# Attention of a two-layer graph-attention and routed-expert kernel: residual additions moved to VectorE, a step less of lag in the second attention, its inverse deviations by logarithm and exponential on ScalarE

## The chip, the cores and the metric

The kernel runs as one program on one core of a Trainium2 chip. The metric is the device time of one execution in microseconds (us), and of several executions the median. The engines of the core are named as the profile names them: PE (TensorE, matrix products and transposes), DVE (VectorE), ACT (ScalarE), POOL (GpSimd) and SP (the queue that issues most transfers).

## What is computed

`x` holds 128 graphs of 128 nodes with 128 features, in float32. Four blocks follow each other, each added to its input:

```python
x = x + _L0_gnn_ref(_layernorm(x), adj, L0_gnn_W, L0_gnn_a)      # attention, 1 head
x = x + _L0_ffn_ref(_layernorm(x), ...)                          # 8 experts, 2 chosen per row, relu
x = x + _L1_gnn_ref(_layernorm(x), adj, L1_gnn_W, L1_gnn_a)      # attention, 4 heads
x = x + _L1_ffn_ref(_layernorm(x), ...)                          # 8 experts, 2 chosen per row, gelu

# attention: h = x W; e = leaky_relu(h a1 + (h a2)^T, 0.2); e = -9e15 where adj == 0
#            out = elu(softmax(e) h)
# layernorm: (x - mean) / sqrt(var + 1e-5)
```

## The kernel before

`X` keeps all rows of all graphs in the on-chip memory: 128 features and, behind them in each row, mean, variance (later inverse deviation, column `P + 1`), two expert weights and a row number. Each of the two layers (`l` = 0, 1) has an attention phase and an expert phase.

**Attention phase.** Four graphs are one group `q`; there are NQ = 32 groups, and the phase is a software pipeline with one group entering per step `t`. Each engine runs its own list of work in order, written by hand in its function `step(t, j, B)`, and the engines meet only by semaphores. An instruction that waits holds back all that is behind it on its engine. In layer 0 a step has one unit (4 graphs, one head), in layer 1 it has four units `u` = 0 to 3 (one graph with four heads each). A unit goes this way: PE scores, DVE maximum `nmx` (`maxima`), ACT `rel` (`rectify`), DVE `es` (`leaky`), ACT `ps` (`exps`), PE transpose, ACT `pT` (`copy_pT`), PE product with `h` (`mix`). In layer 1 `es` and `ps` of a unit come one place behind its maximum, so at place `u` the order on DVE is `es` of the unit before and then `nmx` of this one, and on ACT it is `rel` of this one and then `ps` of the one before.

When all heads of a group are mixed, DVE scales the product by the inverse row sums (`weigh`, `weigh_half` in two halves in layer 1, tile `hp`), ACT takes an exponential (`exp_less`, tile `ex`), DVE forms the elu plus one (`elu`, tile `mn`), and POOL adds it to the rows in `X` (`add_elu`, L429). Then comes the routing for the expert phase: PE transposes the new rows (`transposes2`), ACT copies (`copy_x2T`), PE takes the gate logits; DVE takes the statistics (`row_stats` with i = 1, `row_moments`), scales the logits by the inverse deviation (`take_logits`, tile `lg`), and chooses two experts and a slot for each row. This is done for two groups together, one batch in two steps: `first` and `second` in one, `ranks` on PE, `weights` and `place` in the next. POOL then scatters the rows of the batch to memory by 8 indirect transfers (L461), four in each of two steps.

**Normalization.** `row_stats` and `row_moments` on DVE also serve the group that enters. The power -1/2 of the variance is in layer 0 made on ACT (`log_of_variance`, L810, and `inverse_deviation`, L817), in layer 1 by DVE (`add_eps`, L952) and POOL (`deviations`, L414). In layer 1 the entering rows are then scaled on POOL (`scale_rows`, L422), which also splits the summands of the scores into three bf16 parts (`split_sums`, L436 to L444).

**Lags.** In layer 1 with step `t`: `exp_less` and `elu` of group t-5 (ACT at the end of place 2, DVE in place 3 behind `nmx`), `add_elu` of group t-6, `transposes2` and `logits` of group t-7, `take_logits` of group t-8. The phase ends 9 steps after the last group entered (7 in layer 0). After it the table of tiles is made, the last scatter has to land, and the expert phase runs 155 tiles of 128 rows, with PE nearly always busy.

Of the kernel before, what the change touches and what calls it, by code (L numbers as in the profile page):

```python
# [34 lines left out]
P = 128  # L35
# [17 lines left out]
def build_program(nc, x, adj, gnn_w, gnn_a, gate_w, gate_b, w1, b1, w2, b2, consts, out):  # L53
# [20 lines left out]
    with ExitStack() as ctx:  # L74
# [33 lines left out]
        neghalf = sb("neghalf", [P, 2, QG])  # L108
# [86 lines left out]
        stats_done, moments, eps_added, rstd = sem("stats_done"), sem("moments"), sem("eps_added"), sem("rstd")  # L195
# [176 lines left out]
        def _(pool):  # L372
# [11 lines left out]
            pool.memset(neghalf[:, :, :], -0.5)  # L384
# [23 lines left out]
            def deviations(l, t):  # L408

                n = l * MOMENTS + t + 2  # L410
                groups = of_step(l, t)
                var = moment(groups, P + 1, P + 2)
                pool.wait_ge(eps_added, t + 2)
                pool.tensor_tensor(var, var, neghalf[:, 0:len(groups), :], ALU.pow).then_inc(rstd, 1)  # L414
                pool.wait_ge(rstd, n)

            def scale_rows(q):

                n = NQ + q + 1
                wait(pool, xT_done, n - 2)  # L420
                rows = X[:, QG * q:QG * q + QG, :]
                pool.tensor_tensor(xn[q % 2][:, :, :], rows[:, :, 0:P], each(rows[:, :, P + 1], P),  # L422
                                   ALU.mult).then_inc(xn_ready, 1)

            def add_elu(l, q):

                rows = X[:, QG * q:QG * q + QG, 0:P]
                pool.wait_ge(elu_done, l * NQ + q + 1)
                pool.tensor_tensor(rows, rows, mn[q % 2][:, :].rearrange("p (g d) -> p g d", g=QG),  # L429
                                   ALU.add).then_inc(resid_done, 1)  # L430
# [15 lines left out]
            for l in range(2):  # L446
                for t in range(-1, NQ + 8 + 2 * l):
                    q = t - 4 - 2 * l
                    if 0 <= q < NQ:
                        add_elu(l, q)  # L450
# [4 lines left out]
                    if l and of_step(l, t):  # L455
                        deviations(l, t)
                    b, part = divmod(t - 8 - 2 * l, BQ)
# [32 lines left out]
        def _(pe):  # L490
# [21 lines left out]
            for l in range(2):  # L512
# [3 lines left out]
                def transposes(t, j):  # L516
                    if not there(t, 1, NQ):
                        return
                    if there(t, 6 + l, NQ):
                        pe.wait_ge(x2T_copied, l * NQ + t - 5 - l)  # L520
                    elif l:
                        wait(pe, sums_copied, t - 1)
# [98 lines left out]
                def logits(t):  # L621
                    if not there(t, 5 + 2 * l, NQ):
                        return
                    q = t - 5 - 2 * l
                    wait(pe, lg_done, l * NQ + q)
                    placed = l * NR + min(max((t - 8 - 2 * l) // BQ + 1, 0), NR)
# [7 lines left out]
                def ranks(t):  # L634

                    b, exists = batch(t, 8 + 2 * l)
# [5 lines left out]
                    pe.wait_ge(lg_done, l * NQ + min(t - 5 - 2 * l, NQ))  # L642
# [36 lines left out]
                attention_steps(pe, step, 7 + 2 * l)  # L679
# [45 lines left out]
        def _(act):  # L725
# [11 lines left out]
            for l in range(2):  # L737
# [67 lines left out]
                def log_of_variance(t):  # L805
                    groups = of_step(l, t)
                    if l == 0 and groups:
                        var = moment(groups, P + 1, P + 2)
                        act.wait_ge(moments, t + 2)
                        act.activation(var, var, ACT.Ln, bias=eps_col[:, :]).then_inc(logged, 1)  # L810

                def inverse_deviation(t):
                    groups = of_step(l, t)
                    if l == 0 and groups:
                        var = moment(groups, P + 1, P + 2)
                        act.wait_ge(logged, t + 2)
                        act.activation(var, var, ACT.Exp, scale=-0.5).then_inc(rstd, 1)  # L817

                def copy_x2T(t):
                    if there(t, 5 + 2 * l, NQ):  # L820
                        q = t - 5 - 2 * l
# [3 lines left out]
                def exp_logits(t):  # L825
                    b, exists = batch(t, 8 + 2 * l)
# [4 lines left out]
                def step(t, j, B):  # L831
# [12 lines left out]
                    else:  # L844
                        late = later(l, t, j, B)
                        for u in range(4):
                            rectify(t, j, u)
                            exps(t, j, u)
                            copy_pT(t, j, u)
# [5 lines left out]
                            elif u == 2:  # L855
                                exp_less(*late[0:2])
                            else:
# [5 lines left out]
                attention_steps(act, step, 7 + 2 * l)  # L863
# [22 lines left out]
        def _(dve):  # L886
# [29 lines left out]
            for l in range(2):  # L916
# [27 lines left out]
                def add_eps(t):  # L944

                    groups = of_step(l, t)
                    if not groups:
                        return
                    n = l * MOMENTS + t + 2
                    var = moment(groups, P + 1, P + 2)  # L950
                    dve.wait_ge(moments, n)
                    dve.tensor_scalar(var, var, EPS, None, ALU.add).then_inc(eps_added, 1)  # L952

# [63 lines left out]
                def elu(t, j):  # L1017
# [5 lines left out]
                    wait(dve, resid_done, l * NQ + t - 5)  # L1023
# [13 lines left out]
                def first(t, n):  # L1037

                    b, exists = batch(t, 7 + 2 * l)
# [26 lines left out]
                def second(t, n):  # L1066

                    b, exists = batch(t, 7 + 2 * l)
# [22 lines left out]
                def weights(t, n):  # L1091

                    b, exists = batch(t, 8 + 2 * l)
# [21 lines left out]
                def place(t, n):  # L1115

                    b, exists = batch(t, 8 + 2 * l)
# [24 lines left out]
                def step(t, j, B):  # L1142
                    if l == 0:
# [28 lines left out]
                        second(t, 1)  # L1172
                        weights(t, 3)
# [3 lines left out]
                    else:  # L1177
                        late = later(l, t, j, B)
                        for u in range(4):
# [15 lines left out]
                            else:  # L1195
                                second(t, 1)
                                weights(t, 3)
                            maxima(t, j, u)
# [5 lines left out]
                            elif u == 2:  # L1204
                                weigh_half(t - 4, 0)
                                first(t, 7)
# [143 lines left out]
```

## Time and profile before

| | |
|---|---|
| median of 3 runs | 1412.7 us (1405.93 to 1414.82) |
| profiled execution | 1417.33 us, of which the span of the trace is 1415.5 us |
| mean granted PE clock | 0.927 of full |
| busy, whole span | PE 1238.0, PE weight load 1146.5, DVE 1221.2, ACT 975.5, POOL 824.4 us |
| attention of layer 0, its steps | about 28 to 305 us |
| experts of layer 0 | about 324 to 636 us |
| attention of layer 1, its steps | about 645 to 1088 us |
| experts of layer 1 | about 1108 us to the end |

Times are counted from the start of the span. "Start to start" is the distance between the starts of two instructions of one engine; since the end of one overlaps with the start of the next by 0.07 to 0.12 us, it is shorter than the duration that a row gives. "Busy" counts the whole duration, also when an instruction is held up after it started. The granted clock is given as a share of the full 2.4 GHz, so 0.5 is 1.2 GHz.

### The profile page before, as it was taken

The numbers are of one execution on the slowest core, as the hardware profiler recorded it, in microseconds if no ns is written. First come the engines' busy times: TensorE is split into PE (matmuls) and PEld (weight loads), VectorE is DVE, ScalarE is ACT, GpSimd is POOL, SyncE is SP. The second block draws the span as 40 slices with busy tenths as digits, with TensorE's granted clock in tenths as the row PEclk, the third lists the DMA queues.
The fourth block names the chain that finished last, engine by engine and source line by source line (L and its number), as shares of the span: only waits on it lengthen the run. The fifth ranks groups of instructions, "written<-read, shape, count | busy, mean of one in ns | idle before, by whom it ended". The sixth has DMA issues, their size and how long they took to land. (4 is left out here: it accounts for less than half of the span.)

```text
span 1415.5 us, 37499 instructions
## 1 busy us (share of the span) xinstructions
PE 1238.0 (87%) x10370; PEld 1146.5 (81%) x10418; DVE 1221.2 (86%) x4839; ACT 975.5 (69%) x3172; POOL 824.4 (58%) x864
## 2 busy tenths in 40 slices
PE   4888888825999999986999999999983699999997
PEld 3777777725999999985888788887882699999997
DVE  2799999957999999975899889999975599999997
ACT  3887778603666666655988888888960366666665
POOL 0156666676555555554548767877766355555554
PEclk9999999856999999997999899999975799999999
DMA  6911111111222222219200000000001122222221
GB/s 186 189 33 32 33 36 34 38 45 37 73 68 67 73 67 72 65 37 252 63 1 25 25 17 25 25 23 23 23 26 37 50 65 66 73 68 70 72 71 34
DMA packets 114407, 82.03 MB, mean 58 GB/s; under 512 B 23239, under 2 KB 105691, under 8 KB 114208
## 3 DMA queue, kind: packets, MB, share of 16 engines
q1 hardware_dynamic: 96096, 45.38, 13.2%
q0 software_dynamic: 18112, 34.27, 7.3%
q8 instruction: 92, 1.51, 0.5%
q14 instruction: 107, 0.88, 0.2%
HBM read 43.44 MB, written 39.66 MB: 59 GB/s over the span
## 5 line engine op out<-in xcount | busy, mean ns | idle before, releaser
L879 ACT ACTIVATE hh<-bank,wst 128x128 f32<-128x128 f32 x1240 | 353.7, 368 | 185.6 <-PE bank L706 185.6
L706 PE MATMUL bank<-xsT,wst 128*128 128x128 f32 x2480 | 331.6, 278 | 0.0
L718 PE MATMUL bank<-experts,hh 128*128 x2480 | 329.5, 276 | 1.1 <-ACT hh L879 1.1
L461 POOL DMA_INDIRECT rows_by_pair<-X,idx_rows x256 | 251.1, 981 | 98.3 <-issue 70.6
L706 PEld LDWEIGHTS bank<-xsT,wst 128*128 128x128 f32 x2480 | 305.4, 194 | 0.0
L718 PEld LDWEIGHTS bank<-experts,hh 128*128 128x128 f32 x2480 | 303.7, 193 | 1.4 <-issue 1.4
L483 POOL DMA_INDIRECT out_dram<-yo,xs x155 | 160.8, 1037 | 146.2 <-issue 80.7
L483 POOL DMA_INDIRECT between_blocks<-yo,xs x155 | 162.2, 1046 | 137.4 <-DVE yo L1301 73.3
L780 ACT ACTIVATE ps<-es,negm 128x128 f32<-128x128 f32 x512 | 164.0, 407 | 0.0
L1281 DVE COPY wst<-experts 128x258 f32 x620 | 155.5, 293 | 0.6
L1278 DVE TENSOR_SCALAR xsn<-xs 128x128 f32<-128x128 f32 x310 | 111.2, 359 | 49.6 <-DMA xs<-rows_by_pair 31.2
L429 POOL TENSOR_TENSOR X<-X,mn 128x512 f32<-128x512 f32 x64 | 76.1, 1189 | 114.8 <-DVE mn L1024 114.2
L605 PE MATMUL bank<-hs,pT 128*128 128x33 f32 x1024 | 135.5, 278 | 0.0
L873 ACT ACTIVATE xsT<-bank 128x128 f32<-128x128 f32 x310 | 90.8, 293 | 62.4 <-PE bank L700 62.3
L960 DVE TENSOR_REDUCE nmx<-bank 128x4 f32<-128x512 f32 x160 | 108.3, 677 | 26.7 <-PE bank L562 17.9
L605 PEld LDWEIGHTS bank<-hs,pT 128*128 128x128 f32 x1024 | 129.8, 199 | 0.6 <-issue 0.6
L1293 DVE SCALAR_TENSOR_TENSOR ya<-bank,xs,xb 128x128 f32<-128x128 f32 x310 | 107.6, 347 | 20.7 <-PE bank L718 6.2
L767 ACT ACTIVATE rel<-bank 128x512 f32<-128x512 f32 x160 | 96.6, 604 | 41.0 <-DVE nmx L960 40.7
L700 PE MATMUL bank<-ident,xsn 128*128 128x128 f32 x310 | 86.2, 278 | 42.9 <-DVE xsn L1278 42.7
L929 DVE BATCH_NORM_STATS2 st<-X 128x6 f32<-128x128 f32 x512 | 110.1, 276 | 14.7 <-POOL X L429 8.8
L978 DVE SCALAR_TENSOR_TENSOR es<-bank,rel 128x512 f32<-128x512 f32 x160 | 109.3, 683 | 15.1 <-ACT rel L767 14.8
L582 PE MATMUL bank<-ident,ps 128*128 128x128 f32 x640 | 104.0, 287 | 12.5 <-ACT ps L777 9.3
(150 smaller groups left out, 2410.1 us busy)
## 6 DMA issues: line engine op xcount, KB each, us to landing
xs<-rows_by_pair SPq DMA_DIRECT2D x310, 66.5 KB
X<-in_x_dram SPq DMA_DIRECT2D x32, 256.0 KB, 4.0
X<-between_blocks SPq DMA_DIRECT2D x32, 256.0 KB, 4.0
experts<-in_L_ffn_W_dram SPq DMA_DIRECT2D x32, 128.0 KB, 2.6
rows_by_pair<-X,idx_rows POOLq DMA_INDIRECT x256, 2.3
between_blocks<-yo,xs POOLq DMA_INDIRECT x155
out_dram<-yo,xs POOLq DMA_INDIRECT x155
rows_by_pair<-no_row SPq DMA_DIRECT2D x1, 1862.0 KB, 15.3
```

Of the source, the lines that this page charges most:

```text
L461: pool.indirect_dma_start(rows_dram, bass.IndirectOffsetOnAxis(ap=idx_rows[l][:, n:n + 1], axis=0), X[:, n, :], None).then_inc(scattered, 16)
L483: pool.indirect_dma_start(result, bass.IndirectOffsetOnAxis(ap=xs[j][:, ROW - 1:ROW].bitcast(U32), axis=0), yo[j % 4][:, :], None, bounds_ ...
L605: mm = pe.matmul(O_[u // 2][:, c:c + hs + 1], p_i, hs1[ph][:, u * H + i, :], start=True, stop=True)
L706: mm = pe.matmul(HH_[k][:, c * P:(c + 1) * P], wst[k][:, c // 2, (c % 2) * P:(c % 2 + 1) * P], xsT[k % 2][:, :], start=True, stop=True)
L718: mm = pe.matmul(y, hh[k % 2][:, 2 * e + c, :], w2_c.rearrange("p a d -> p (a d)"), start=(c == 0), stop=(c == 1))
L780: ins = act.activation(p_i, e_i, ACT.Exp, bias=negm[u][:, i:i + 1])
L879: ins = act.activation(hh[k % 2][:, c, :], HH_[k][:, c * P:(c + 1) * P], func, bias=wst[k][:, c // 2, HID + c % 2:HID + c % 2 + 1])
L929: ins = dve.bn_stats(st[t % RQ][:, i, g, :], graph(q, g, 0, P))
L960: dve.tensor_reduce(nmx[k][:, :], E_[k][:, :].rearrange("p (b c) -> p b c", b=4), AX_X, ALU.max, negate=True).then_inc(max_done, 1)
L978: dve.scalar_tensor_tensor(es[k][:, :], E_[k][:, :], ALPHA, rel[k][:, :], ALU.mult, ALU.add).then_inc(e_done, 1)
L1278: dve.tensor_scalar(xsn[j % 4][:, :], xs[j][:, 0:P], xs[j][:, P:P + 1], xs[j][:, P + 1:P + 2], ALU.subtract, ALU.mult).then_inc(xsn_done, 1)
L1281: copied = dve.tensor_copy(wst[j % 4][:, e, :], experts[:, bass.ds(pair[e], 1), 0:SECOND].rearrange("p a c -> p (a c)"))
```

## The change

In both layers the addition of the elu to the rows leaves POOL (`add_elu` goes) and becomes `residual` on DVE. In layer 0 it also subtracts one, so `b2_all` is lowered by one in place of two. In layer 0 the new rows come behind `second(t, 1)`, and `place(t, 0)` and `place(t, 1)` move a place back in the step. In layer 1 `exp_less` moves from place 2 to place 1 (ahead of `rel` of place 2), `elu` from place 3 (behind `nmx`) to place 2 (behind `weigh_half`), and `residual` stands in place 3 ahead of `nmx`. All that follows it, from `transposes2` to the scatter, is one step earlier, so the phase has 8 steps of tail and not 9. The inverse deviations of layer 1 are made on ACT at place 3, the logarithm between `rel` and `ps`, the exponential between `ps` and `pT`; `add_eps` and `deviations` go. POOL's `scale_rows` now waits for `rstd` of the step before.

```diff
-            def deviations(l, t):
...
-                pool.wait_ge(eps_added, t + 2)
-                pool.tensor_tensor(var, var, neghalf[:, 0:len(groups), :], ALU.pow).then_inc(rstd, 1)
...
             def scale_rows(q):
 
                 n = NQ + q + 1
+                pool.wait_ge(rstd, MOMENTS + q + 1)
...
-            def add_elu(l, q):
...
-                for t in range(-1, NQ + 8 + 2 * l):
-                    q = t - 4 - 2 * l
-                    if 0 <= q < NQ:
-                        add_elu(l, q)
+                for t in range(-1, NQ + 8 + l):
...
                 def transposes2(t):
-                    if not there(t, 5 + 2 * l, NQ):
-                        return
-                    q = t - 5 - 2 * l
+                    if not there(t, 5 + l, NQ):
+                        return
+                    q = t - 5 - l
...
                         for u in range(4):
                             rectify(t, j, u)
+                            if u == 3:
+                                log_of_variance(t)
                             exps(t, j, u)
+                            if u == 3:
+                                inverse_deviation(t)
                             copy_pT(t, j, u)
...
                             elif u == 1:
                                 copy_xT(t, j)
-                            elif u == 2:
                                 exp_less(*late[0:2])
...
+                def residual(t, j):
+
+                    if not there(t, 4, NQ):
+                        return
+                    rows, more = xcols(t - 4, 0, P), mn[j % 2][:, :].rearrange("p (g d) -> p g d", g=QG)
+                    dve.wait_ge(elu_done, l * NQ + t - 3)
+                    if l:
+                        ins = dve.tensor_tensor(rows, rows, more, ALU.add)
+                    else:
+                        ins = dve.scalar_tensor_tensor(rows, more, -1.0, rows, ALU.add, ALU.add)
+                    ins.then_inc(resid_done, 1)
...
                 def take_logits(t):
-                    if not there(t, 6 + 2 * l, NQ):
-                        return
-                    q = t - 6 - 2 * l
+                    if not there(t, 6 + l, NQ):
+                        return
+                    q = t - 6 - l
                     dve.wait_ge(logits_done, l * NQ + q + 1)
                     dve.wait_ge(rstd, l * MOMENTS + q + 7 + l)
...
                         negated_leaky_max(t, j, 0)
-                        place(t, 0)
                         row_stats(t, 1)
                         first(t, 1)
-                        place(t, 1)
+                        place(t, 0)
                         row_stats(t, 0)
                         first(t, 2)
+                        place(t, 1)
```

The order of DVE at place 2 and 3 of a placing step of layer 1, from `es` of place 2 to `nmx` of place 3. Before:

```order
L978 SCALAR_TENSOR_TENSOR es<-bank,rel 128x512
L1100 TENSOR_REDUCE den<-EX 128x8
L960 TENSOR_REDUCE nmx<-bank 128x4
L1013 TENSOR_TENSOR hp<-bank,rinv 128x256
L1105 RECIPROCAL den<-den 128x8
```

and, after the statistics and moments of that place:

```order
L952 TENSOR_SCALAR X<-X 128x2x4
L969 SCALAR_TENSOR_TENSOR negm<-nmx 128x4
L978 SCALAR_TENSOR_TENSOR es<-bank,rel 128x512
L1111 TENSOR_TENSOR X<-num,den 128x8x2
L960 TENSOR_REDUCE nmx<-bank 128x4
L1024 SCALAR_TENSOR_TENSOR mn<-ex,hp 128x512
L1139 TENSOR_SCALAR idx_rows<-slotf 128x8
L1033 TENSOR_TENSOR lg<-bank,X 128x32
```

Of the changed kernel, the whole stretch, to `lg` of the next step:

```order
L949 SCALAR_TENSOR_TENSOR es<-bank,rel 128x512
L1082 TENSOR_REDUCE den<-EX 128x8
L931 TENSOR_REDUCE nmx<-bank 128x4
L984 TENSOR_TENSOR hp<-bank,rinv 128x256
L994 SCALAR_TENSOR_TENSOR mn<-ex,hp 128x512
L1087 RECIPROCAL den<-den 128x8
```

and, again after the statistics of that place, from its moments on:

```order
L922 BN_AGGR X<-st 128x2 x8
L940 SCALAR_TENSOR_TENSOR negm<-nmx 128x4
L949 SCALAR_TENSOR_TENSOR es<-bank,rel 128x512
L1093 TENSOR_TENSOR X<-num,den 128x8x2
L1004 TENSOR_TENSOR X<-X,mn 128x4x128
L931 TENSOR_REDUCE nmx<-bank 128x4
L1121 TENSOR_SCALAR idx_rows<-slotf 128x8
L1015 TENSOR_TENSOR lg<-bank,X 128x32
```

The elu (`mn`) moved from behind `nmx` of place 3 to behind `hp` of place 2, the addition of epsilon (L952) is gone, and the residual (L1004) stands ahead of `nmx` of place 3.

The order of ACT from place 1 to the first row of the next step, layer 1. Before:

```order
L743 ACTIVATE xnT<-bank 128x512
L767 ACTIVATE rel<-bank 128x512
L780 ACTIVATE ps<-es,negm 128x128 x4
L788 ACTIVATE pT<-bank 128x512
L794 ACTIVATE ex<-hp,minus_one 128x512
L767 ACTIVATE rel<-bank 128x512
L780 ACTIVATE ps<-es,negm 128x128 x4
L788 ACTIVATE pT<-bank 128x512
L749 ACTIVATE sumsT<-bank 128x128
L757 ACTIVATE hs<-bank 128x16x32
L767 ACTIVATE rel<-bank 128x512
```

Of the changed kernel:

```order
L721 ACTIVATE xnT<-bank 128x512
L772 ACTIVATE ex<-hp,minus_one 128x512
L745 ACTIVATE rel<-bank 128x512
L758 ACTIVATE ps<-es,negm 128x128 x4
L766 ACTIVATE pT<-bank 128x512
L745 ACTIVATE rel<-bank 128x512
L788 ACTIVATE X<-X,eps_col 128x2x4
L758 ACTIVATE ps<-es,negm 128x128 x4
L795 ACTIVATE X<-X 128x2x4
L766 ACTIVATE pT<-bank 128x512
L727 ACTIVATE sumsT<-bank 128x128
L735 ACTIVATE hs<-bank 128x16x32
```

`ex` moved from behind `pT` of place 2 to behind `xnT` of place 1, and the logarithm and the exponential stand around `ps` of place 3.

## Rows read from the trace of the kernel before

**Rows 1.** Windows, layer 1: length; busy PE, PEld, DVE, ACT, POOL; clock; DMA share, GB/s.

```profile
740.00:1034.00 294.00, 275.56 (x2449) 239.40 (x2482) 274.82 (x1058) 254.86 (x678) 224.65 (x252) 0.97 0.07 23
```

**Rows 2.** Waits view, 740 to 1034 us: total us, times, longest.

```profile
ACT rel L767 <- DVE nmx L960: 31.5, 45, 1.8
...
DVE es L978 <- ACT rel L767: 6.5, 14, 0.7
```

**Rows 3.** Timeline of ACT, first and last of 30 `ex`: start, duration.

```profile
681.35 0.73 ACT L794 ACTIVATE ex<-hp,minus_one 128x512 f32<-128x512 f32 x1
...
1046.02 0.71 ACT L794 ACTIVATE ex<-hp,minus_one 128x512 f32<-128x512 f32 x1
```

**Rows 4.** Timeline of DVE, layer 1, a placing step and into the next.

```profile
894.56 0.41 DVE L1013 TENSOR_TENSOR hp<-bank,rinv 128x256 f32<-128x256 f32 x1
...
898.28 0.68 DVE L960 TENSOR_REDUCE nmx<-bank 128x4 f32<-128x512 f32 x1
...
899.55 0.18 DVE L1033 TENSOR_TENSOR lg<-bank,X 128x32 f32<-128x32 f32 x1
...
900.53 0.68 DVE L960 TENSOR_REDUCE nmx<-bank 128x4 f32<-128x512 f32 x1
```

**Rows 5.** Timeline of ACT, the same steps, from `rel` of place 3.

```profile
899.00 0.60 ACT L767 ACTIVATE rel<-bank 128x512 f32<-128x512 f32 x1 [1.04 <-DVE nmx L960]
899.49 1.27 ACT L780 ACTIVATE ps<-es,negm 128x128 f32<-128x128 f32 x4
...
901.77 0.60 ACT L767 ACTIVATE rel<-bank 128x512 f32<-128x512 f32 x1
...
904.37 0.62 ACT L767 ACTIVATE rel<-bank 128x512 f32<-128x512 f32 x1
```

**Rows 6.** Timeline of ACT, layer 0: logarithm and exponential of the variance.

```profile
154.97 0.30 ACT L810 ACTIVATE X<-X,eps_col 128x8 f32<-128x8 f32 x1
...
155.65 0.22 ACT L817 ACTIVATE X<-X 128x8 f32<-128x8 f32 x1
```

**Rows 7.** Timeline of all engines, layer 0, around POOL's addition.

```profile
155.63 0.68 DVE L1024 SCALAR_TENSOR_TENSOR mn<-ex,hp 128x512 f32<-128x512 f32 x1
...
156.23 0.17 DVE L1108 TENSOR_TENSOR num<-is_first,EX 128x16 f32<-128x16 f32 x1
156.40 1.17 POOL L429 TENSOR_TENSOR X<-X,mn 128x512 f32<-128x512 f32 x1 [2.94 <-DVE mn L1024]
...
156.43 1.18 DVE L1111 TENSOR_TENSOR X<-num,den 128x16 f32<-128x16 f32 x1
```

**Rows 8.** Timeline of DVE, end of layer 0: the same operation, POOL not adding.

```profile
295.72 0.18 DVE L1111 TENSOR_TENSOR X<-num,den 128x16 f32<-128x16 f32 x1
```

**Rows 9.** Groups by line, DVE, 85 to 268 us: busy, mean ns | idle before.

```profile
L1111 DVE TENSOR_TENSOR X<-num,den 128x16 f32<-128x16 f32 x11 | 13.0, 1179 | 0.4
L1077 DVE TENSOR_TENSOR eq<-eq,cst 128x64 f32<-128x64 f32 x11 | 12.9, 1177 | 0.4
L1124 DVE TENSOR_TENSOR slm<-bank,base 128x224 f32<-128x224 f32 x12 | 4.7, 391 | 5.4 <-PE bank L645 5.4
```

**Rows 10.** Waits view, 85 to 268 us: total us, times, longest.

```profile
PE bank L643 <- DVE lg L1033: 3.2, 7, 0.5
...
ACT ps L777 <- DVE es L978: 1.9, 6, 0.3
```

**Rows 11.** Timeline of PE, layer 1: one of its longer idle times.

```profile
863.00 0.39 PE L557 MATMUL bank<-maskneg,identb 128*128 128x512 bf16 x1 [1.51 <-DVE es L978]
```

**Rows 12.** Windows view, the same stretch, columns as in the first group.

```profile
860.00:870.00 10.00, 8.43 (x67) 7.61 (x67) 8.54 (x29) 8.53 (x24) 8.51 (x11) 0.83 0.09 29
```

**Rows 13.** Timeline of POOL, end of layer 1: first and last of 32 scatters.

```profile
1049.19 1.08 POOL L461 DMA_INDIRECT rows_by_pair<-X,idx_rows  x1 [1.70 <-DVE idx_rows L1139]
...
1103.59 0.96 POOL L461 DMA_INDIRECT rows_by_pair<-X,idx_rows  x1 [0.30 <-issue]
```

**Rows 14.** Timeline of DVE, end of layer 1: its wait for POOL's addition.

```profile
1073.71 0.87 DVE L929 BATCH_NORM_STATS2 st<-X 128x6 f32<-128x128 f32 x4 [4.77 <-POOL X L429]
```

More of the change, by code:

```diff
@@ L194, in build_program @@
         x_in = [sem(f"x_in{j}") for j in range(RQ)]
-        stats_done, moments, eps_added, rstd = sem("stats_done"), sem("moments"), sem("eps_added"), sem("rstd")
+        stats_done, moments, rstd = sem("stats_done"), sem("moments"), sem("rstd")
         logged = sem("logged")
@@ L454, in _ @@
                         scale_rows(t)
-                    if l and of_step(l, t):
-                        deviations(l, t)
-                    b, part = divmod(t - 8 - 2 * l, BQ)
+                    b, part = divmod(t - 8 - l, BQ)
                     if 0 <= b < NR:
@@ L518, in transposes @@
                         return
-                    if there(t, 6 + l, NQ):
-                        pe.wait_ge(x2T_copied, l * NQ + t - 5 - l)
+                    if there(t, 6, NQ):
+                        pe.wait_ge(x2T_copied, l * NQ + t - 5)
                     elif l:
@@ L621, in logits @@
                 def logits(t):
-                    if not there(t, 5 + 2 * l, NQ):
+                    if not there(t, 5 + l, NQ):
                         return
-                    q = t - 5 - 2 * l
+                    q = t - 5 - l
                     wait(pe, lg_done, l * NQ + q)
-                    placed = l * NR + min(max((t - 8 - 2 * l) // BQ + 1, 0), NR)
+                    placed = l * NR + min(max((t - 8 - l) // BQ + 1, 0), NR)
                     wait(pe, placing, (placed - 1) * PLACE_LINKS + 2)
@@ L678, in _ @@
                     pe.wait_ge(consts_pool, 12)
-                attention_steps(pe, step, 7 + 2 * l)
+                attention_steps(pe, step, 7 + l)
                 pe.wait_ge(tvals_done, l + 1)
@@ L806, in log_of_variance @@
                     groups = of_step(l, t)
-                    if l == 0 and groups:
+                    if groups:
                         var = moment(groups, P + 1, P + 2)
-                        act.wait_ge(moments, t + 2)
+                        act.wait_ge(moments, l * MOMENTS + t + 2)
                         act.activation(var, var, ACT.Ln, bias=eps_col[:, :]).then_inc(logged, 1)
@@ L813, in inverse_deviation @@
                     groups = of_step(l, t)
-                    if l == 0 and groups:
+                    if groups:
                         var = moment(groups, P + 1, P + 2)
-                        act.wait_ge(logged, t + 2)
+                        act.wait_ge(logged, l * MOMENTS + t + 2)
                         act.activation(var, var, ACT.Exp, scale=-0.5).then_inc(rstd, 1)
                 def copy_x2T(t):
-                    if there(t, 5 + 2 * l, NQ):
-                        q = t - 5 - 2 * l
+                    if there(t, 5 + l, NQ):
+                        q = t - 5 - l
                         act.wait_ge(x2T_done, l * NQ + q + 1)
@@ L862, in _ @@
                 inverse_deviation(-1)
-                attention_steps(act, step, 7 + 2 * l)
+                attention_steps(act, step, 7 + l)
                 if l:
@@ L942, in row_moments @@
                     ins.then_inc(moments, 1)
-                def add_eps(t):
-                    groups = of_step(l, t)
-                    if not groups:
-                        return
[L949 to L952, printed above, removed]
                 def maxima(t, j, u0):
@@ L1172, in step @@
                         second(t, 1)
+                        residual(t, j)
                         weights(t, 3)
@@ L1197, in step @@
                                 weights(t, 3)
+                                residual(*late[0:2])
                             maxima(t, j, u)
@@ L1205, in step @@
                                 weigh_half(t - 4, 0)
+                                elu(*late[0:2])
                                 first(t, 7)
@@ L1210, in step @@
                                 second(t, 2)
-                                elu(*late[0:2])
                                 second(t, 3)
@@ L1235, in _ @@
                 row_moments(-1)
-                if l:
-                    add_eps(-1)
-                attention_steps(dve, step, 7 + 2 * l)
+                attention_steps(dve, step, 7 + l)
                 link = linker(plan, l * PLAN_LINKS, PLAN_LINKS)
```

30 lines of the change are left out of this document (9 added, 21 removed).

## The prediction

> **What bounds the kernel now.** I read the page first, by its slices, then the windows of each stage, then the waits and timelines of the two attention phases. The two expert phases hold about 620 of the 1415 us, PE is nearly always busy there, and the change touches nothing in them but a constant. What can move is the two attentions.
>
> In the attention of layer 1 no engine is the bound by its sum: of 294 us PE is busy 275.6, DVE 274.8, ACT 254.9 [rows 1]. The steps are bound by a chain that goes to and fro. ACT waits 31.5 us for DVE's maximum (its `rel` at place 3), and in the same stretch DVE waits 6.5 us for ACT's `rel` [rows 2]. The reader is to see a cycle of two parts. At places 2 and 3 DVE has the long work (statistics, moments, routing) and ACT stands idle. From `nmx` of place 3 to `es` of place 2 in the next step ACT has the long work, and DVE just keeps up. The step takes (1046.02 - 681.35) / 29 = 12.57 us [rows 3].
>
> In the attention of layer 0 DVE is the bound. It waits there only for the ranks, 5.4 us in 12 steps [rows 9]. And each of its steps holds an instruction on two small operands in the on-chip memory that takes 1.18 us, beside 0.18 us without POOL at work [rows 8, 9]. It starts 0.03 us after POOL's addition starts and ends with it [rows 7]. So POOL's addition costs DVE about 1.0 us a step.
>
> **Layer 0, part by part.** `residual` reads and writes what `elu` does in size, 512 columns of float32 from the on-chip memory; `elu` holds DVE 0.60 us from start to start [rows 7]. I take 0.60; no row shows this operation on DVE, so I bound it by 0.3 (half of it) and 0.68, its duration. Gone is the hold-up of 1.0 us. The wait for the ranks, 0.45 us in each second step, is now covered by the statistics that were put ahead of it. DVE thus saves 1.0 - 0.6 + 0.45/2 = 0.6 us a step. But PE and ACT run a loop of their own beside it, and wait for DVE directly only 3.2 and 1.9 us in these 23 steps [rows 10], so it may not follow all the way. The gain lies between 5 us (those waits) and 14 us (23 x 0.6); I take 9. At the end of the phase POOL has three additions less between its scatters and DVE three hold-ups less: 3 us more. If the cover of 0.86 us statistics were not enough, the 0.45 would come back, 5 us.
>
> The Trainium skill (page "Perfetto Trace Analysis", section "Optimizing Scalar/DVE Operations") advises to take work off a saturated DVE, to ScalarE or even GpSimd, with the reserve that DVE and GpSimd share a read port so that it might not help between these two. The first half of that advice speaks against this change: 64 additions more on DVE would be 64 x 0.60 = 38 us. The reserve is what the row above shows, since the addition on POOL costs DVE 1.0 us and here only 0.6.
>
> **Layer 1, part by part.** I walk one cycle, from the start of `nmx` at place 3 to the same point a step later, with the starts of rows 4 and 5.
>
> First, the inverse deviation. `lg` of the next step follows `nmx` after 899.55 - 898.28 = 1.27 us [rows 4]. Its wait on `rstd` was for a value two steps old. With one step less of lag it is for the value that ACT makes in this very place: `rel` starts 0.72 after `nmx`, then 0.49 for `rel`, the logarithm (0.2 to 0.3), four `ps` (1.2), and the exponential with its whole 0.22 [rows 4 to 6]. That gives 2.9 us. So DVE stands 1.6 us longer ahead of `lg`, and behind it are queued the reciprocal, `es` and `nmx` of place 0, for which ACT waits. From `lg` to that `nmx` it is 0.98, and 0.72 more to ACT's `rel` of place 0 [rows 4, 5]: 2.9 + 1.7 = 4.6. ACT itself would be there at 0.72 + 2.77 + 0.35 = 3.84 [rows 5], the 0.35 being the two new instructions. The later one counts: 4.6, in place of 3.5 before.
>
> Second, the elu. ACT does place 0 in 2.60 us (`rel`, `ps`, `pT`, a copy) [rows 5], and place 1 has the same four. Then now comes `ex`, 0.72 [rows 3]: it ends at 4.6 + 2.6 + 2.6 + 0.75 = 10.55. On DVE `elu` waits for it directly behind `hp`. DVE's own arrival: `es` of place 2 needs `rel` of place 1, which ends at about 7.8; `es`, a small one, `nmx` and `hp` take 0.6 + 0.1 + 0.6 + 0.35, so DVE stands there at 9.5 and waits about 1 us. Queued behind `elu` are the statistics, the moments, `es` and `nmx` of place 3, and for that ACT and PE wait.
>
> Third, what follows on DVE: `elu` 0.6, the work from `hp` to `nmx`, 898.28 - 894.56 - 0.35 = 3.37 [rows 4], less 0.1 for the addition of epsilon, more 0.6 for `residual`. The next `nmx` starts at 10.55 + 0.6 + 3.87 = 15.0 us. The choosing steps lack a few small ones; I take 14.8 for the mean. In the first two of the 29 intervals there is no routing and no `lg`, 1.4 us less each. Sum: 29 x 14.8 - 2.8 = 426 against 365 [rows 3], **+62 us**. The removed hold-ups of DVE by POOL's addition are already in it, since they fall where DVE now waits anyway.
>
> **PE's clock.** PE waited 1.51 us at 863 for DVE's `es`, and in the window around it the granted clock is 0.83, which is 3.4 us of 10 at 1.2 GHz [rows 11, 12]. The same `es` of place 0 now comes 1.6 us later in each step, so PE idles near 3 us there, and I expect a stretch at the lower level in most steps. Most of it hides, as PE has 275.6 / 294 x 12.57 = 11.8 us of work [rows 1, 3] in 14.8. I take 0.3 us a step, 8 us; the bounds are 0 and 2 us a step.
>
> The Trainium skill (page "TensorE: Matmul & The Clock Gate", section "HAM oscillation — how this bites in real kernels") tells of a kernel whose waits made the clock fall again in every pass of its loop. By that rule each step here would fall, and where PE then becomes the bound it is the third rival below.
>
> **End of layer 1.** The last 32 scatters take 55 us from 1049.19 to 1104.55 [rows 13], 32 x 1.26 = 40 of them POOL's issuing. The rest are waits for DVE and POOL's own additions and powers, with DVE waiting for POOL up to 4.8 us in turn [rows 14]. With the batches a step earlier 8 of the 32 are issued ahead of the last scores, 10 us, and the mutual waits shrink. Between 8 and 17; I take **-13**.
>
> **Sum.** -9 - 3 + 62 + 8 - 13 = +45 us. The profiled execution took 1417.3 us, the median is 4.6 less. 1417.3 + 45 = 1462 of its kind, or **1458 us** against the median of 1412.7.
>
> **The rivals.**
> - *The waits are covered (faster).* If ACT ran ahead of DVE by 1.6 us at place 0 and 1 us at place 2, neither wait would show, and the saved hold-ups would. Then the step of layer 1 stays at 12.5 or falls to 12.2: -9 - 3 - 13 - 5 = 1383 us. For it: ACT has 39 us of slack in 294 [rows 1]. Against it: that slack lies at place 3, where it waits for `nmx`, and both waits begin from there. It decides from where ACT is ahead by the whole 1.6.
> - *Only one wait bites (no change to speak of).* If `lg` alone is hidden, the step is 15.0 - 0.75 - some 0.3 that I counted too high, 13.9: 29 x 13.9 - 365 = +38, with -25 elsewhere and nothing for the clock: 1426 us.
> - *PE becomes the bound (slower still).* If the lower clock holds for 6 us and more of each step, PE needs 11.8 + 3 us and its transposes for ACT come late: step about 16.5, 29 x 16.5 - 365 = +113, less 25: 1500 us.
> - *`residual` is held up in turn.* POOL's splits and scaling still run, and an operation of two inputs was held up to the end of POOL's instruction [rows 7]. At 0.6 us a step (half of POOL's addition) it is 29 x 0.6 = 17 us: 1475, inside the range. The Trainium skill has it as a rule (page "SBUF — State Buffer", section "SBUF: two separate sides"): such an operation and a GpSimd instruction exclude each other for the whole of one.
>
> **How the numbers follow.** Forecast (with the last rival) 0.67, only one wait 0.13, PE the bound 0.12, waits covered 0.08. The range 1425 to 1495 leaves out the covered case and most of the third. Under 1% (14 us) a measurement of this kernel can't tell from no change. Faster by over 1% is the covered case, 0.07; within 1% takes most of the one-wait case, 0.11; slower has the rest, 0.82.
>
> **What would show it.** Layer 1: `lg` waits near 1.6 us a step for ACT's exponential, `mn` near 1 us for `ex`, the distance of two `ex` near 15 us. Layer 0: small operations of 0.2 us where 1.18 stood, and steps 0.4 us shorter. The last scatter of layer 1 within 45 us of the last `nmx`. Wrong it would be if `mn` starts right behind `hp`, or if the stretch from layer 1's first `ex` grows by less than 35 us.

## The result: slower by 3.8%, and the profile after

The changed kernel takes 1464.64 us (median of 4 runs, 1462.84 to 1467.09), the kernel before beside it 1411.48 us. The ratio is 1.038, 95% interval 1.034 to 1.042. The forecast was 1458 us with a range from 1425 to 1495, and "slower" had 0.82.

The span grew from 1415.5 to 1461.0 us, by 45.5 us. It can be split with the `ex` instructions of ACT and the last scatter of layer 1, as [rows 3] and [rows 13] do before. ACT's timeline of the changed kernel, the first and the last `ex` of layer 0, and the first and the 30th of layer 1:

```profile
42.08 0.72 ACT L772 ACTIVATE ex<-hp,minus_one 128x512 f32<-128x512 f32 x1
...
268.74 0.72 ACT L772 ACTIVATE ex<-hp,minus_one 128x512 f32<-128x512 f32 x1 [2.75 <-DVE hp L963]
...
660.22 0.77 ACT L772 ACTIVATE ex<-hp,minus_one 128x512 f32<-128x512 f32 x1
...
1098.96 0.72 ACT L772 ACTIVATE ex<-hp,minus_one 128x512 f32<-128x512 f32 x1
```

POOL's timeline at the end of layer 1, a scatter that waits long, and the last one:

```profile
1116.05 0.96 POOL L439 DMA_INDIRECT rows_by_pair<-X,idx_rows  x1 [15.67 <-DVE idx_rows L1121]
...
1149.33 0.96 POOL L439 DMA_INDIRECT rows_by_pair<-X,idx_rows  x1 [0.30 <-issue]
```

And of the kernel before, the same first and last `ex` of layer 0:

```profile
41.88 0.72 ACT L794 ACTIVATE ex<-hp,minus_one 128x512 f32<-128x512 f32 x1
...
285.62 0.72 ACT L794 ACTIVATE ex<-hp,minus_one 128x512 f32<-128x512 f32 x1 [2.10 <-DVE hp L992]
```

| stretch, us | before | after | change | forecast |
|---|---|---|---|---|
| start to first `ex` of layer 1 | 681.35 | 660.22 | -21.1 | -12 |
| 29 intervals of layer 1 | 364.67 | 438.74 | +74.1 | +62 and +8 for the clock |
| from there to the end of the last scatter | 58.53 | 51.33 | -7.2 | -13 |
| rest (experts of layer 1) | 310.95 | 310.71 | -0.2 | 0 |
| span | 1415.5 | 1461.0 | +45.5 | +45 |

The sum came out as forecast because two misses cancel: up to the first `ex` of layer 1 the gain is 9 us larger, and layer 1 lost 10 us more (4 in its steps, 6 at its end). Not all of the 9 us belong to the change. From the last scatter of layer 0 to the first `ex` of layer 1, where the code is the same, it is 361.7 us before and 359.4 after, and in the runs below it lies between 360.0 and 363.3. The medians lie 53 us apart and not 45.5, since the profiled execution of before was 5.9 us above its median and that of after 1.8 us below.

**Layer 1.** The waits view of the changed kernel, 745 to 1084 us (total us, times, longest), answers to [rows 2]:

```profile
ACT rel L745 <- DVE nmx L931: 65.5, 43, 2.8
...
PE bank L535 <- DVE es L949: 44.6, 23, 3.0
DVE lg L1015 <- ACT X L795: 34.8, 22, 2.1
DVE mn L994 <- ACT ex L772: 24.2, 22, 1.9
```

Both new waits are there once in every step: `lg` waits 34.8 / 22 = 1.58 us for ACT's exponential of the variance, `mn` 24.2 / 22 = 1.10 us for `ex`. In the kernel before, `mn` waited for `ex` 0.4 us in all over 294 us, and `lg` for no exponential. The first two lines are their followers: ACT's wait for the maximum has doubled, from 31.5 us in 294 to 65.5 in 339, and PE waits for `es` up to 3.0 us. One cycle on DVE, to be laid beside [rows 4] (`mn` of place 2, residual and `nmx` of place 3, `lg` and `nmx` of place 0):

```profile
963.47 0.69 DVE L994 SCALAR_TENSOR_TENSOR mn<-ex,hp 128x512 f32<-128x512 f32 x1 [0.99 <-ACT ex L772]
...
967.05 0.69 DVE L1004 TENSOR_TENSOR X<-X,mn 128x512 f32<-128x512 f32 x1
967.66 0.68 DVE L931 TENSOR_REDUCE nmx<-bank 128x4 f32<-128x512 f32 x1
...
970.54 0.19 DVE L1015 TENSOR_TENSOR lg<-bank,X 128x32 f32<-128x32 f32 x1 [2.12 <-ACT X L795]
...
971.52 0.68 DVE L931 TENSOR_REDUCE nmx<-bank 128x4 f32<-128x512 f32 x1
```

And on ACT, to be laid beside [rows 5]:

```profile
962.71 0.73 ACT L772 ACTIVATE ex<-hp,minus_one 128x512 f32<-128x512 f32 x1
...
968.37 0.60 ACT L745 ACTIVATE rel<-bank 128x512 f32<-128x512 f32 x1 [2.81 <-DVE nmx L931]
968.87 0.30 ACT L788 ACTIVATE X<-X,eps_col 128x8 f32<-128x8 f32 x1
969.07 1.26 ACT L758 ACTIVATE ps<-es,negm 128x128 f32<-128x128 f32 x4
970.23 0.20 ACT L795 ACTIVATE X<-X 128x8 f32<-128x8 f32 x1
...
972.24 0.60 ACT L745 ACTIVATE rel<-bank 128x512 f32<-128x512 f32 x1 [0.68 <-DVE nmx L931]
```

The reader is to follow 967.66 (`nmx`), 968.37 (`rel`), 970.23 to 970.43 (the exponential), 970.54 (`lg`), 971.52 (`nmx` of place 0), 972.24 (its `rel`). From `nmx` to `lg` it is 2.88 us, where it was 1.27 [rows 4]. The logarithm and the exponential cost ACT 0.3 us, but the exponential comes behind four `ps`, and DVE's whole queue stands behind `lg`. ACT itself loses 0.68 us again, waiting for the `nmx` that waited for it. The residual holds DVE 0.61 us from start to start (967.05 to 967.66).

**PE's clock.** Windows of the changed kernel, layer 1, as [rows 1], and three windows of 10 us:

```profile
745.00:1085.00 340.00, 295.37 (x2408) 256.93 (x2406) 264.62 (x1020) 254.82 (x697) 153.37 (x196) 0.88 0.06 19
```

```profile
960.00:970.00 10.00, 8.81 (x84) 7.61 (x83) 7.08 (x30) 7.19 (x22) 1.04 (x1) 1.00 0.00 0
970.00:980.00 10.00, 8.23 (x77) 6.97 (x77) 8.80 (x32) 9.28 (x27) 8.24 (x10) 1.00 0.12 37
980.00:990.00 10.00, 7.20 (x55) 6.33 (x55) 8.32 (x34) 6.97 (x21) 4.98 (x7) 0.84 0.07 22
```

The granted clock fell from 0.97 to 0.88 while PE had the same work in more time. PE's timeline shows the level in one operation, four transposes of the same form: 0.60 us at 2.4 GHz (granted clock 1.00 in that stretch) and 1.06 us at 1.2 GHz (0.50):

```profile
971.53 0.39 PE L535 MATMUL bank<-maskneg,identb 128*128 128x512 bf16 x1 [2.71 <-DVE es L949]
972.64 0.60 PE L596 MATMUL bank<-ident,X 128*128 128x128 f32 x4
...
986.12 0.39 PE L535 MATMUL bank<-maskneg,identb 128*128 128x512 bf16 x1 [2.80 <-DVE es L949]
987.62 1.06 PE L596 MATMUL bank<-ident,X 128*128 128x128 f32 x4
```

**Layer 0.** Groups by line, DVE, 85 to 268 us of the changed kernel, against [rows 9]:

```profile
L1106 DVE TENSOR_TENSOR slm<-bank,base 128x224 f32<-128x224 f32 x12 | 4.5, 373 | 0.0
...
L1059 DVE TENSOR_TENSOR eq<-eq,cst 128x64 f32<-128x64 f32 x12 | 2.7, 224 | 0.4
...
L1093 DVE TENSOR_TENSOR X<-num,den 128x16 f32<-128x16 f32 x13 | 2.2, 171 | 0.0
```

The two operations that took 1177 and 1179 ns, one in each kind of step, now take 224 and 171 ns, and the wait for the ranks (5.4 us) is gone. A step takes (268.74 - 42.08) / 31 = 7.31 us, where it took (285.62 - 41.88) / 31 = 7.86. The gain lies in the 23 intervals from the fifth `ex` to the 28th: 190.4 us before, 174.0 after, 0.71 us each. The first four intervals are as before, the last four gained 0.7 us in all.

### The profile page after: what moved, and what is told of

Same layout as the page of the kernel before. It is cut to its first block and busy times, and to the rows that moved or that the text cites. A ratio compares the mean times of both kernels' runs of the same rounds, so it can differ in the third digit from the quotient of the medians.

```text
span 1461.0 us, 37477 instructions
## 1 busy us (share of the span) xinstructions
PE 1260.9 (86%) x10418; PEld 1164.6 (80%) x10418; DVE 1206.2 (83%) x4864; ACT 991.4 (68%) x3250; POOL 693.6 (47%) x760
## 5 line engine op out<-in xcount | busy, mean ns | idle before, releaser
L1259 DVE TENSOR_SCALAR xsn<-xs 128x128 f32<-128x128 f32 x310 | 110.9, 358 | 49.4 <-DMA xs<-rows_by_pair 30.6
L583 PE MATMUL bank<-hs,pT 128*128 128x33 f32 x1024 | 144.4, 289 | 0.0
L583 PEld LDWEIGHTS bank<-hs,pT 128*128 128x128 f32 x1024 | 139.6, 211 | 0.4 <-issue 0.4
L535 PE MATMUL bank<-maskneg,identb 128*128 128x512 bf16 x160 | 65.3, 408 | 62.5 <-DVE es L949 62.5
L949 DVE SCALAR_TENSOR_TENSOR es<-bank,rel 128x512 f32<-128x512 f32 x160 | 109.3, 683 | 11.8 <-ACT rel L745 10.0
L560 PE MATMUL bank<-ident,ps 128*128 128x128 f32 x640 | 109.7, 298 | 9.3 <-ACT ps L755 4.6
```

Source lines behind the costliest of these rows:

```text
L560: mm = pe.transpose(PT_[:, i * P:(i + 1) * P], ps[k][:, i * P:(i + 1) * P], ident[:, :])
L583: mm = pe.matmul(O_[u // 2][:, c:c + hs + 1], p_i, hs1[ph][:, u * H + i, :], start=True, stop=True)
L949: dve.scalar_tensor_tensor(es[k][:, :], E_[k][:, :], ALPHA, rel[k][:, :], ALU.mult, ALU.add).then_inc(e_done, 1)
L1259: dve.tensor_scalar(xsn[j % 4][:, :], xs[j][:, 0:P], xs[j][:, P:P + 1], xs[j][:, P + 1:P + 2], ALU.subtract, ALU.mult).then_inc(xsn_done, 1)
```

## Experiments

The theory: in layer 1 two waits for ACT make the loss, `lg` for the exponential of the variance and `mn` for `ex`, each in a loop between DVE and ACT that nothing covers; in layer 0 the gain is the hold-up that POOL's addition gave DVE. The first four runs change only where an instruction stands in layer 1. They were timed beside the kernel before (1413.73 us, median of 7); the last three beside 1412.04 us (7).

### The exponential ahead of `ps`

```diff
                             if u == 3:
                                 log_of_variance(t)
-                            exps(t, j, u)
-                            if u == 3:
                                 inverse_deviation(t)
+                            exps(t, j, u)
```

> The changed kernel with one edit: at place 3 of layer 1 ACT makes the exponential of the variance directly behind the logarithm, ahead of ps. Theory of the two waits: rstd is there 1.2 us earlier, lg waits some 0.5 us a step in place of 1.6, ACT then starts rel of place 0 by its own work, the step falls by 0.75 us, and over 27 steps the time falls by 20 us to 1445. Rival (the step is set by DVE's added 0.6 us and by PE at the lower clock, and the wait of lg only fills a gap): no change, 1460 to 1470.

Measured: 1435.7 us (ratio 1.015, 1.011 to 1.019), 29 us under the changed kernel, where I had expected 20. Its waits, 745 to 1040 us:

```profile
ACT rel L745 <- DVE nmx L930: 54.7, 21, 2.8
...
DVE mn L993 <- ACT ex L772: 24.2, 20, 1.9
...
DVE lg L1014 <- ACT X L795: 12.1, 11, 1.1
```

`lg` now waits in each second step only, 0.6 us in the mean of the 20 steps and no longer 1.6. From its first `ex` to its 30th the step fell from 15.13 to (1072.72 - 662.25) / 29 = 14.15 us: one microsecond less of wait, a step one microsecond shorter. The wait of `mn` stayed. The rival of no change (1460 to 1470) falls.

### `ex` at the end of place 0

```diff
                                 copy_x2T(t)
                                 exp_logits(t)
+                                exp_less(*late[0:2])
                             elif u == 1:
                                 copy_xT(t, j)
-                                exp_less(*late[0:2])
```

> The changed kernel with one edit: ex of layer 1 is made at the end of place 0 on ACT in place of place 1. Theory of the two waits: mn finds ex ready and its wait of 1.04 us goes, but ACT reaches rel of place 1, which es of place 2 needs, 0.6 us later; net 0.45 us a step, 12 us less, 1453. Rival (what costs is that elu stands ahead of nmx of place 3, not its wait for ex): ex earlier brings nothing and delays rel, 0.6 us x 29 more, 1482.

Measured: 1440.15 us (ratio 1.020, 1.017 to 1.023), 24 us under the changed kernel, twice what I expected. Its waits, 745 to 1040 us:

```profile
DVE lg L1015 <- ACT X L795: 30.6, 18, 2.1
...
DVE es L949 <- ACT rel L745: 13.9, 20, 1.0
```

`mn` waits for `ex` no more. Part of the wait came back one instruction earlier: `ex` now delays `rel` of place 1, and `es` waits for that. I had counted 0.6 us for that return. It was 13.9 us in 295, 0.7 us a step, but the step still fell by 0.94, to (1072.15 - 660.61) / 29 = 14.19 us. The granted clock from the first `ex` to the 30th is 0.93 here and 0.94 in the run before this one, against 0.89 in the changed kernel. So both steps gave back clock, too; how much of either gain that is, no run separates. The rival of 1482 us, that only elu's place ahead of `nmx` costs, falls: moving `ex` alone brought 24 us.

### `ex`, elu and residual behind the maximum

`ex` goes back to the end of place 2, and elu and residual stand behind `nmx` of place 3. The lag stays a step shorter.

```diff
                                 weigh_half(t - 4, 0)
-                                elu(*late[0:2])
                                 first(t, 7)
...
                                 weights(t, 3)
-                                residual(*late[0:2])
                             maxima(t, j, u)
...
                                 second(t, 2)
+                                elu(*late[0:2])
                                 second(t, 3)
                                 place(t, 4)
+                                residual(*late[0:2])
```

> The changed kernel with ex of layer 1 back at place 2 on ACT, and elu and residual both behind nmx of place 3 on DVE, residual last of the step. Lag and inverse deviation stay as changed. Theory of the two waits: no wait for ex (1.04 us), and 1.2 us of DVE work move from ahead of nmx to where DVE waits 1.6 us for the exponential of the variance anyway; step 12.6 in place of 15.1, 70 us less, 1395. Rival (the lower clock of PE or the added 0.6 us set the step): at most the wait goes, 1435.

Measured: 1382.32 us (ratio 0.979, 0.976 to 0.982). These displacements together take 82 us from the changed kernel, and the kernel ends 31 us under the one before; what `ex`, elu and residual bring singly is not separated. Its waits, 745 to 1010 us:

```profile
ACT rel L745 <- DVE nmx L932: 21.9, 42, 0.8
...
DVE lg L1016 <- ACT X L795: 8.7, 10, 0.9
```

The wait of `mn` is gone. That of `lg` fell from 1.6 us a step to 0.4, though the exponential stayed behind `ps`: elu and residual are now 1.2 us of useful work between `nmx` and `lg`. The step is (1019.93 - 661.61) / 29 = 12.36 us, and the granted clock 1.00. Of the 2.77 us by which it is shorter, the two waits are 1.1 + 1.2 = 2.3; the clock rose beside it from 0.89 to 1.00, and its share is not separated.

### The exponential ahead of `ps`, with elu and residual behind the maximum

The edits of the first and of the third run together.

> The edits of the first and third kernel of this call together: exponential of the variance ahead of ps, elu and residual behind nmx. Theory: step 11.8 to 12.2 in layer 1, where PE's own work of 11.8 us a step becomes the bound; 10 to 20 us below the third kernel, 1375 to 1385, which is below the kernel before the change. Rival: the gains don't add, since DVE is now late behind nmx by 2.4 us of elu, residual and the second choice; then within 5 us of the third kernel.

Measured: 1374.19 us (ratio 0.973, 0.970 to 0.976). The step is (1014.30 - 662.39) / 29 = 12.13 us. It is faster than both kernels. Neither wait is left: DVE's longest in 745 to 1000 us is now the one for `rel`.

```profile
DVE es L949 <- ACT rel L745: 8.4, 23, 0.5
```

DVE's timeline from `nmx` of place 3 to that of place 0:

```profile
955.96 0.68 DVE L931 TENSOR_REDUCE nmx<-bank 128x4 f32<-128x512 f32 x1
956.56 0.68 DVE L994 SCALAR_TENSOR_TENSOR mn<-ex,hp 128x512 f32<-128x512 f32 x1
957.16 0.16 DVE L1121 TENSOR_SCALAR idx_rows<-slotf 128x8 uint32<-128x8 f32 x1
957.27 0.69 DVE L1004 TENSOR_TENSOR X<-X,mn 128x512 f32<-128x512 f32 x1
957.88 0.18 DVE L1015 TENSOR_TENSOR lg<-bank,X 128x32 f32<-128x32 f32 x1
...
958.86 0.68 DVE L931 TENSOR_REDUCE nmx<-bank 128x4 f32<-128x512 f32 x1
```

From `nmx` to `lg` it is 1.92 us, all of it work, and the next `nmx` starts 2.90 us after the first, against 3.86 in the changed kernel.

### Layer 0's part alone

The kernel before, with `residual` on DVE and the new order of places in layer 0 only:

```diff
-                    if 0 <= q < NQ:
+                    if l and 0 <= q < NQ:
                         add_elu(l, q)
...
                         second(t, 1)
+                        residual(t, j)
                         weights(t, 3)
```

> The kernel before, with layer 0's part of the change alone: residual on VectorE, the new rows behind second, place(t, 0) and place(t, 1) a place back; layer 1 is as before. My theory: the traces of before and after put layer 0's share at 21 us (the first `ex` of layer 1 starts at 660.2 us in place of 681.4), and it doesn't depend on layer 1: 1412 - 21 = 1391 us. The rival, that the two profiled executions differ there for another reason (a clock that happened to be higher in one), gives the 12 us of my forecast or less: 1400 to 1412 us.

Measured: 1387.93 us (ratio 0.985, 0.980 to 0.989), 24 us under before; the rival of 12 us or less falls. In its profile, whose span is 29.0 us under that of before, layer 0 gave 19.1 us (the first `ex` of layer 1 starts at 662.22). The other 10 us came in layer 1, whose code is that of before: 29 intervals in 1016.89 - 662.22 = 354.67 us against 364.67. ACT's timeline of the kernel before shows single long steps in its layer 1, as 15.1 and 14.1 us here:

```profile
776.04 0.71 ACT L794 ACTIVATE ex<-hp,minus_one 128x512 f32<-128x512 f32 x1
...
791.18 0.71 ACT L794 ACTIVATE ex<-hp,minus_one 128x512 f32<-128x512 f32 x1
...
803.60 0.71 ACT L794 ACTIVATE ex<-hp,minus_one 128x512 f32<-128x512 f32 x1
...
817.68 0.73 ACT L794 ACTIVATE ex<-hp,minus_one 128x512 f32<-128x512 f32 x1
```

It has four of them (15.14, 14.08, 15.05 and 14.09 us, at a granted clock of 0.77, 0.88, 0.77 and 0.88), this experiment one (13.52 us at 0.87); the others, from the fourth on, took 11.5 to 13.0 us at 1.00, but for the 29th of the kernel before (12.60 us at 0.73, here 11.50 at 1.00). The first long step, as a window and with the wait of PE in it:

```profile
776.04:791.18 15.14, 13.76 (x98) 12.25 (x99) 13.05 (x54) 11.34 (x31) 11.10 (x13) 0.77 0.05 18
```

```profile
780.53 0.39 PE L557 MATMUL bank<-maskneg,identb 128*128 128x512 bf16 x1 [1.28 <-DVE es L978]
```

The same step in this experiment, and below it the whole of layer 1:

```profile
760.67 0.39 PE L557 MATMUL bank<-maskneg,identb 128*128 128x512 bf16 x1 [1.27 <-DVE es L978]
```

```profile
756.19:768.73 12.54, 11.27 (x111) 9.86 (x110) 12.33 (x48) 11.09 (x31) 10.36 (x12) 1.00 0.06 22
662.00:1017.00 355.00, 336.32 (x3088) 289.41 (x3088) 336.10 (x1288) 318.20 (x851) 259.30 (x291) 1.00 0.07 21
```

So 10 us of layer 1 go with a few steps in which the clock fell, and the wait of PE there is the same, 1.28 us with a fall and 1.27 without. Whether layer 0's part had a hand in it, or only that execution was lucky, isn't settled; the median gained 24 us and the profile 29.

### Layer 1's part alone

The changed kernel with POOL's addition and the old order of places in layer 0:

```diff
+                    if l == 0 and 0 <= t - 4 < NQ:
+                        add_elu(t - 4)
...
                         second(t, 1)
-                        residual(t, j)
                         weights(t, 3)
```

> The changed kernel with layer 0's part taken back: POOL adds the elu there and the places of layer 0 stand as before; layer 1 is as changed. My theory: all of layer 0's gain goes and nothing else, 1465 + 21 = 1486 us, steps of layer 1 at 15.1 us as in the changed kernel. The rival, that layer 1's loss depends on what layer 0 left behind (a lower clock, a later transfer), gives another step of layer 1 than 15.1 us, and a sum of the two single parts that misses 1465 us by over 8 us.

Measured: 1485.49 us (ratio 1.053, 1.049 to 1.056), as expected to the microsecond. The intervals of layer 1 are (1120.39 - 680.36) / 29 = 15.17 us against 15.13. The two single parts add up: -24.1 + 73.5 = +49.4 us against 53.2 for the whole change.

### Only the order of layer 0's places taken back

```diff
+                        place(t, 0)
                         row_stats(t, 1)
                         first(t, 1)
-                        place(t, 0)
+                        place(t, 1)
                         row_stats(t, 0)
                         first(t, 2)
-                        place(t, 1)
```

> The changed kernel with only the order of layer 0's places taken back (place(t, 0) and place(t, 1) where they stood, each ahead of the statistics); the residual stays on VectorE. My theory: the wait for the ranks, 0.45 us in each second step, comes back, at most 5 us in the phase: 1465 to 1470 us, and the rest of layer 0's 21 us is the hold-up by POOL's addition. The rival, that the order itself made the gain by letting PE and ACT run ahead (the steps shortened by more than VectorE's saved time), gives 1475 to 1485 us.

Measured: 1473.7 us (ratio 1.046, 1.042 to 1.050), 9 us over the changed kernel. It lies between the two expectations. Groups by line, DVE, 85 to 268 us:

```profile
L1106 DVE TENSOR_TENSOR slm<-bank,base 128x224 f32<-128x224 f32 x11 | 4.3, 392 | 7.6 <-PE bank L623 7.6
```

A step of layer 0 takes (275.08 - 41.29) / 31 = 7.54 us here, against 7.31. The wait for the ranks is back and larger than before the change (7.6 / 11 = 0.69 us each and not 0.45). In the kernel before it is 0.23 us where PE makes the ranks in 0.60 us at 2.4 GHz, and 0.73 where they take 1.05 us at 1.2 GHz. Seven of the 11 waits here are like that (0.22 to 0.73); the other four are 1.01 to 1.32 us at a clock of 1.00, and there PE begins the ranks only 1.7 to 2.7 us behind `pc`, where it is 0.9 to 1.0 else. What makes PE late there is not shown. So the order is worth 9 us. The move of the addition alone is read from this run and the one before it, which differ by it alone: 1485.49 - 1473.7 = 11.8 us.

## Why the prediction held, and where its terms were off

- **The two waits of layer 1.** The mechanism was right, in place and in size: `lg` was to wait 1.6 us longer and waits 1.58, `mn` about 1 us and waits 1.10. The first two runs take one wait each and get 29 and 24 us; together with the later elu the steps come down to 12.13 us. The rival *the waits are covered* falls by the changed kernel's own rows. *Only one wait bites* falls, too, since each, removed alone, gave over 20 us.
- **The length of a step.** The term was 14.8 us and 0.3 for the clock, 15.1 in all, for a step with routing; the 27 of them took (438.74 - 26.12) / 27 = 15.28. The first two intervals took 686.34 - 660.22 = 26.1 us, about 1 us less than that sum had for them, so that the mean of all 29, 15.13, meets the 15.1 by luck.
- **The clock.** Its term of 8 us, 0.3 a step, was probably a little too small. Eight of the 27 intervals ran at 1.00 throughout and took 14.90 to 15.06 us, as 977.62 - 962.71 = 14.91; the other 19 had clocks from 0.76 to 0.89. So the walk's 14.8 was right to some 0.1 us, and the clock's share is about 27 x (15.28 - 14.93) = 9 us. That is an estimate: all eight are of one of the two kinds of step (choosing and placing take turns), and a step after a long one is shortened. *PE becomes the bound* didn't happen: the clock was 0.88 over the phase, and a step 15.1 us and not 16.5. The Trainium skill (page "TensorE: Matmul & The Clock Gate", section "HAM oscillation — how this bites in real kernels") describes a clock that falls in each pass of a loop. The trace agrees for 19 of the 27 intervals and not for the eight that stayed at 1.00.
- **The residual's price.** Taken as 0.60 us, measured 0.61. The rival *`residual` is held up in turn* didn't come: its mean over 22 of layer 1 is 682 ns, that of an elu without a hold-up. It was drawn from what POOL's addition did to small operations [rows 7], and found nothing to bite on, since at that place POOL issues scatters or waits. A small operation that met POOL's scaling of the rows did take 0.74 us in place of 0.21. But the rule doesn't hold for every instruction of POOL. In layer 1 of the kernel before, POOL's power, which takes 1.68 us and has both operands in the on-chip memory, overlaps the same two operations of DVE that its addition held up in layer 0 for 1.18 us, and they take 0.17 and 0.21 us:

```profile
910.01 1.68 POOL L414 TENSOR_TENSOR X<-X,neghalf 128x8 f32<-128x8 f32 x1
```

```profile
910.52 0.21 DVE L1077 TENSOR_TENSOR eq<-eq,cst 128x64 f32<-128x64 f32 x1
```

- **Layer 0 was mis-sized.** "I take 9" was 17.1 us. The 23 steady steps were counted rightly, and 16.4 us of the gain lie in them, 0.71 us each. What failed is that I took off a third because PE and ACT "may not follow all the way". They followed fully, and a step fell by even more than the 0.6 us that DVE saves by my sum; the granted clock of the phase rose from 0.92 to 0.96 with it, and how much of the excess is the clock's, no run separates. The 3 us at the end were 1.9, from the last `ex` to the end of the last scatter. And the reorder, priced at 5 us should its cover fail, was worth 9: without it the wait for the ranks is longer than in [rows 9], as PE comes late to them in four steps of 11.
- **The end of layer 1 was mis-sized,** "I take -13" was -7.2. The batches did come a step earlier, but in steps that are themselves longer; with steps of 12.13 us (the fourth run) the same stretch takes 48.8 us, 9.7 less than before. DVE's last batches still wait for the exponential (1.38 us), for `ex` (1.04 us) and for the ranks (1.87 us), and POOL stood 15.67 us for `idx_rows`. The last scatter started 1149.33 - 1103.29 = 46 us after the last `nmx`, a little more than the 45 I had named.
- **Work on a saturated DVE.** The Trainium skill (page "Perfetto Trace Analysis", section "Optimizing Scalar/DVE Operations") says that taking work off a saturated DVE may make sense. Here the opposite move, 32 additions put on DVE in layer 0, is worth some 12 us. The reserve that the same section makes, the port that DVE shares with GpSimd, is what decided: 1177 ns fell to 224 ns.

## What to carry to other kernels

In a software pipeline of in-order queues, a wait's price isn't that of the instruction that produces the value, but the whole distance to where it stands in the producer's queue, and all that is queued behind the waiter pays it. Layer 1's part of this change, the lag shorter by a step among it, was worth having (1374 us against 1388 with layer 0's part alone; the lag's own share is not separated), but only when the new waits were given work to hide behind: put the work that needs a late value behind the instruction for which the other engine waits, not ahead of it. And walk one cycle of the loop with starts from the timeline; it gave the step at full clock to 0.1 us (14.8 forecast, 14.9 measured).

An operation that DVE does in 0.6 us may be cheaper there than on POOL, even when DVE is the bound, if in its time on POOL it holds up a DVE instruction by 1.0 us. Look for small operations whose duration ends together with one of POOL's.

## What the runs showed of the hardware that I had not expected

- **The same code at another granted clock.** Layer 1 of the kernel before took 364.67 us at a clock of 0.96 over the phase, and 354.67 us at 1.00 in the run with layer 0's part alone. A difference of 10 us in a phase has to be read beside its clock.
- **Two waits of PE, nearly equal, with other consequences.** After 2.71 us of waiting at 971.53 the transposes ran at 2.4 GHz (0.60 us), after 2.80 us at 986.12 the same four ran at 1.2 GHz (1.06 us). So it is in the kernel before and the run with layer 0's part alone: 1.28 us with a fall, 1.27 without. One wait's length alone does not tell whether the clock will fall.
- **The wait behind a removed stall grew.** Taking away the hold-up of 1.0 us raised DVE's wait for the ranks from 0.45 to 0.69 us each, where the old order was kept. The rise lies in four waits of over 1 us, in which PE comes late to the ranks.
- **Not every instruction of POOL holds DVE up.** POOL's addition of 128x512 made small operations of DVE take 1.18 us; beside its power on 128x8, 1.68 us long, they took 0.17 and 0.21 us.
